# Three of the context loads of a fused perceiver block on ScalarE's DMA queue instead of SyncE's

## What was changed

The loads of k tiles 1, 3 and 5 leave SyncE's program and are issued by ScalarE, behind `par` and the identity and ahead of its first activation. Tiles 0, 2, 4, 6 and both halves of tile 7 stay on SyncE's queue, and so do x, the tables and all weights. Semaphores, destinations and everything that reads the tiles stay as they are.

```diff
             sp.dma_start(xs[:, :], x).then_inc(s_x, 16)
             ctx_v = ctx_in.rearrange("b (k p) n -> p k b n", p=P)
             raw_v = raw[:, :].rearrange("p (k b n) -> p k b n", k=KT, b=B)
-            for k in range(KT - 1):
+            for k in range(0, KT - 1, 2):
                 sp.dma_start(raw_v[:, k], ctx_v[:, k]).then_inc(s_ctx[k], 16)
             for h, cols in halves():
                 sp.dma_start(raw_v[:, KT - 1, :, cols], ctx_v[:, KT - 1, :, cols]).then_inc(s_ctx[KT - 1 + h], 16)
...
         def _(act):
             act.dma_start(par[:, :], params).then_inc(s_par, 16)
             act.dma_start(ident, consts[:, C_ID:C_ID + P]).then_inc(s_cst, 16)
+            ctx_v = ctx_in.rearrange("b (k p) n -> p k b n", p=P)
+            raw_v = raw[:, :].rearrange("p (k b n) -> p k b n", k=KT, b=B)
+            for k in range(1, KT - 1, 2):
+                act.dma_start(raw_v[:, k], ctx_v[:, k]).then_inc(s_ctx[k], 16)
```

## The computation

```python
def fake_quant(x, scale, zp):
    q = clip(round(x / scale + zp), 0, 255)
    return (q - zp) * scale

x = x + fake_quant(layernorm(x), s1, z1) @ fake_quant(ctx, s2, z2)   # (64,1024) @ (1024,1024), for each of 2 batches
x = x + attention(layernorm(x), Wq, Wk, Wv, Wo)
x = x + ffn(layernorm(x), qweight, scales, bias, lora_A, lora_B)
```

## The kernel as it stood

| | |
|---|---|
| time, median of 3 runs | 99.02 us (98.95 to 99.11) |
| the profiled execution: its own time | 99.45 us |
| the profiled execution: its span | 97.6 us |
| TensorE busy in matmuls | 79.3 us, 81% of the span |
| VectorE busy | 54.8 us, 56% |
| ScalarE busy | 30.5 us, 31% |
| DMA queue q1 (SyncE's and ScalarE's loads; the page gives one total) | 22.68 MB, 63.4% of 16 engines' span |
| the granted TensorE clock | full speed in all 40 slices |

### Profiler output for the unedited kernel

The page is one execution under the profiler, slowest core; times in us unless marked ns, Lnnn a source line. Parts: engine busy times, 40 slices in busy tenths (PEclk is TensorE's granted clock), DMA queues, the critical chain, the costliest instruction groups (busy, mean ns, idle before and its releaser), DMA issues.

```text
span 97.6 us, 1325 instructions
## 1 busy us (share of the span) xinstructions
PE 79.3 (81%) x520; PEld 48.1 (49%) x525; DVE 54.8 (56%) x120; ACT 30.5 (31%) x52; POOL 10.6 (11%) x8
## 2 busy tenths in 40 slices
PE   0000059999999999999999988899999999899970
PEld 0000034454346444446875645435444886698960
DVE  5287999985855502504380399942300088682971
ACT  3200540000207800002030057814999910841000
POOL 7940079300000000000000000000000000000000
PEclk9999999999999999999999999999999999999999
DMA  1999999999999999999999997000000000000032
GB/s 22 316 397 420 415 404 418 406 410 386 377 387 389 386 386 386 383 406 411 408 408 368 380 228 208 25 0 0 0 0 0 0 0 0 0 7 0 0 134 81
DMA packets 9445, 22.82 MB, mean 234 GB/s; under 512 B 736, under 2 KB 2400, under 8 KB 9440
## 3 DMA queue, kind: packets, MB, share of 16 engines
q1 hardware_dynamic: 9152, 22.68, 63.4%
q10 hardware_dynamic: 288, 0.07, 0.3%
HBM read 22.22 MB, written 0.52 MB: 233 GB/s over the span
## 4 chain that ended last, share of the span: by engine, by line
PE 73%; DVE 14%; DMA 4%; ACT 4%; issue 2%; DVEq 0%
PE bank L689 21%; PE bank L820 14%; PE bank L658 14%; PE bank L833 8%; DMA par<-params_dram 4%; PE bank L780 3%; PE bank L638 3%; DVE ctxq L550 3%; DVE rmax L548 3%; PE bank L683 2%; PE bank L841 2%; PE bank L753 2%; ACT ctxq L351 1%; ACT q L316 1%; DVE stats L456 1%
## 5 line engine op out<-in xcount | busy, mean ns | idle before, releaser
L475 DVE TENSOR_SCALAR ctxq<-raw,sc,par 128x1024 uint8<-128x1024 f32 (+1 forms) x18 | 13.8, 830 | 1.7 <-DMA raw<-ctx_dram 1.7
L820 PE MATMUL bank<-raw,turned 128*128 128x256 f32 (+1 forms) x48 | 14.0, 452 | 0.1
L689 PE MATMUL bank<-wq,nT 128*128 128x512 f32 x32 | 14.0, 594 | 0.0
L658 PE MATMUL bank<-ctxq,shift_parts 128*64 128x512 f16 x64 | 11.5, 444 | 1.1 <-ACT q1T L319 1.1
L820 PEld LDWEIGHTS bank<-raw,turned 128*128 128x128 f32 x48 | 9.0, 190 | 4.9 <-issue 3.8
L645 PE MATMUL bank<-identb,q 128*128 128x128 bf16 x8 | 1.0, 308 | 12.1 <-ACT q L316 12.1
L689 PEld LDWEIGHTS bank<-wq,nT 128*128 128x128 f32 x32 | 6.0, 190 | 7.3 <-issue 7.2
L689 PE MATMUL bank<-wkv,nT 128*128 128x256 f32 x32 | 8.7, 395 | 0.0
L366 ACT ACTIVATE qwf<-raw 128x1024 fp32r<-128x1024 int8 x8 | 7.7, 1039 | 0.0
L586 DVE TENSOR_TENSOR bF<-bTs,bF 32x1024 fp32r<-32x1024 f32 x2 | 2.4, 1218 | 9.3 <-ACT bF L369 9.3
L658 PE MATMUL bank<-ctxq,q1T 128*64 128x512 f16 x32 | 7.1, 440 | 0.0
(11 more groups left out here) (108 smaller groups left out, 104.5 us busy)
## 6 DMA issues: line engine op xcount, KB each, us to landing
raw<-ctx_dram SPq DMA_DIRECT2D x7, 1024.0 KB, 12.5
wq<-wqT_dram SPq DMA_DIRECT2D x4, 1024.0 KB, 15.4
raw<-woT_dram SPq DMA_DIRECT2D x4, 1024.0 KB, 14.0
wkv<-wkvT_dram SPq DMA_DIRECT2D x2, 1024.0 KB, 15.7
raw<-ctx_dram SPq DMA_DIRECT2D x2, 512.0 KB, 18.2
raw<-qwT_dram SPq DMA_DIRECT2D x1, 1024.0 KB, 18.0
xs<-x_dram SPq DMA_DIRECT2D x1, 512.0 KB, 4.1
raw<-bias_dram SPq DMA_DIRECT2D x1, 512.0 KB, 19.8
```

Source lines behind the costliest of these rows:

```text
L475: nc.vector.tensor_scalar(to[:, cols], src[:, cols], sc[:, 1:2], par[:, Z2:Z2 + 1], ALU.mult, ALU.add).then_inc(s_u8, 1)
L658: last = nc.tensor.matmul(XP[h][toks, :], lhsT(toks), ctxq[:, at0:at0 + HALF], start=(k == 0 and n == 0), stop=(k == KT - 1 and n == 2))
L689: last = nc.tensor.matmul(dst, nT[:, k, :], weight(k), start=(k == 0), stop=(k == KT - 1))
L820: last = nc.tensor.matmul(WOP[j][:, 0:n], cT[:, k, :], wo[:, k, at0:at0 + n], start=(k == 0), stop=(k == KT - 1))
```

## Timing with the edit

Slower: a run takes 1.6% more time than it did.

The changed kernel takes 100.68 us (median of 4 runs, 100.21 to 100.93), the kernel before 98.98 us beside it; the ratio is 1.0156, with a 95% interval of 1.0116 to 1.0196. That is slower, by about 1.6 us, twice the 0.8 us forecast; 1.0156 x 99.02 is 100.57 us, at the very top of the range given (98.9 to 100.6).

A forecast was written before the change was run, and what follows sets the result against it. The prediction took TensorE's cross product to set the pace where the change acts; 99.02 us plus a 0.76 us stall for tile 4 gave 99.8 us, range 98.9 to 100.6, with chances 0.08 faster, 0.24 same, 0.68 slower.

The forecast's parts named there:

- the 0.8 us forecast: Whole kernel: a slowdown of 0.76 us, from 99.02 to 99.8 us, all from TensorE stalling for tile 4.
- The two queues share the DMA engines about evenly: Tile loads: SyncE's and ScalarE's queues share evenly, so tile 4 lands only when both have moved 6.5 MB, at 20.41 us.
- Tile 4 is the late one: Cross product: tile 4 lands at 20.41 us, is ready at 21.95 after quantising, but TensorE wants it at 21.19.
- a lead of SyncE's queue as the way to no slowdown: Loads: SyncE's queue leads by a few hundred kilobytes, tile 4 lands before 19.65, no stall, 99.0 us; chance of same 0.24.
- the forecast's own 2.57 us for 1 MB: Tile loads: 1 MB takes 2.57 us, from tile 5 landing at 20.41 us and tile 6 at 22.98 before the change.
- not near 15: Tile loads: tiles 2 and 3 were forecast to arrive near 15 us, after tiles 0 and 1 near 10 to 11.
- one of 0.76 us for tile 4: Cross product: TensorE wants tile 4 at 21.19 us, it is ready at 21.95, so TensorE stalls by 0.76 us.
- TensorE takes 1.75 us for a tile: Cross product: 72 matmuls in 10.47 us, 145 ns each, 1.75 us for a k tile's twelve; dates demand for tile 4.
- TensorE sets the pace: Cross product, where the change acts: TensorE is the limit, with 72 matmuls back to back in 10.47 us from 14.21 us.
- nothing behind the cross product gave the stall back: After the stall: tiles 5 to 7 follow in TensorE's own pace and nothing later recovers the 0.76 us.
- The issues on ScalarE: ScalarE's start: three issues of about half a microsecond each fall in 4.71 us of idle time before its first needed activation.
- x wasn't late: Load of x: it has to share, but its statistics start at 6.12 us without waiting on it; if late, 100.5 us.

## Looking back

### Why the forecast had the direction right and the size at half

**The main cause.** The changed kernel is slower because tile 5, the last of the three on ScalarE's queue, lands at 22.4 us instead of 20.4, and TensorE stands still until it is quantised. With tile 5 alone put back on SyncE's queue the kernel took 99.41 us against 99.00 before and 100.68 as changed, so the late tile is about three quarters of the loss.

**The stall is not the loss.** TensorE stood 1.63 us ahead of tile 5, and that this equals the 1.6 us lost is chance. In that profile it was done with tile 4 at 22.36 us, 0.86 us before the kernel before began tile 5 (23.22): its product had started 0.35 us earlier and had reached its faster pace after three slow half tiles instead of four (a half tile is the six matmuls of one batch). It began tile 5 0.77 us later than before, and the two spans differ by that 0.8 us.

**The span follows tile 5.** In four profiles VectorE starts on tile 5 at 22.39, 23.21, 23.21 and 23.70 us (the changed kernel; the first activation ahead of the issues; the issues held back to 3.18 us; the identity in two halves), and the spans are 98.4, 99.2, 99.2 and 99.7 us: 76.0 us after that start in every one, although TensorE's stall ahead of tile 5 was anything from 1.42 to 1.90 us. That also bears on why the changed kernel's runs spread over 0.7 us: the same packets landed 0.8 us apart in two profiles.

**"The two queues share the DMA engines about evenly": the step that failed.** It was meant in bytes. They are about even in packets, one row of a transfer each: from 0 to 7 us SyncE's queue moved 369 packets and ScalarE's 328, but 1.45 MB against 0.23, since the 256 packets of the parameters and the identity stood ahead of ScalarE's tiles and each took a turn, as a row of 4 KB does. From 7 to 13 us, with equal rows on both, it was 321 packets and 1.21 MB against 326 and 1.27. By 12.15 us, when tile 1 landed, SyncE's queue had moved 2.51 MB and ScalarE's 1.30. Two runs show that it is the packets: with the identity's 128 packets moved to the other queue, both had moved 1.9 MB at 12.15 us, and tile 5 landed at 19.3 us; with the identity's bytes cut into twice the packets, SyncE's lead at 12.15 us grew from 1.21 MB to 1.75, and the kernel took 101.56 us. Issuing the three tiles 1.5 us later left tile 5 at 23.21 us, where it had landed in one of two profiles without that delay too.

The Trainium skill, DMA: Bandwidth & Descriptors, section Queues, rings and completion order, says that each DMA engine goes round the queues that have work and drains a whole packet of one before it switches, typically 9 to 17 descriptors (each moves one run of bytes). With the round the trace agrees: 326 rows against 321 where both queues had rows of 4 KB, and nearly even counts with very uneven bytes before that. The size of a turn differs here. In the changed kernel's trace, take all pairs of 4 KB rows that start between 7 and 20.5 us. Where two starts are 152 to 157 ns apart, about the time of one row, 469 pairs are of one queue and 1199 of both; where they are 308 to 313 ns apart, it is 990 and 393. At most other distances the two kinds are about as many. So an engine as a rule changed queue after every row, and the measurement decides.

**"Tile 4 is the late one": missed with it.** With SyncE's queue 1.2 MB ahead, tile 4 was there when VectorE came to it; it went from tile 3 to tile 4 without a pause at 17.27 us. Late were ScalarE's own tiles, 5.1 us apart (12.2, 17.3, 22.4 us) where one queue alone had brought a tile in 2.57. The forecast named a lead of SyncE's queue as the way to no slowdown; a lead of 1.2 MB only moved the lateness to the other queue. Nor does an even share make tile 4 the late one. Tile 2 would then land when both queues had moved 5 MB, by the forecast's own 2.57 us for 1 MB at 16.6 us and not near 15. In the run with the identity moved, where the bytes were even, VectorE waited 1.95 us and began tile 2 at 16.79, and TensorE stood 0.88 us for it. That this kernel took 99.81 us, just the 99.8 forecast, is chance: the stall forecast was one of 0.76 us for tile 4.

**"TensorE takes 1.75 us for a tile": a second, smaller miss.** That mean mixes two paces, as TensorE's timeline of the kernel before shows (each row begins a half tile; cut between):

```profile
14.21 1.07 PE L658 MATMUL bank<-ctxq,shift_parts 128*64 128x512 f16 x4 [1.11 <-ACT q1T L319]
...
15.49 1.07 PE L658 MATMUL bank<-ctxq,shift_parts 128*64 128x512 f16 x4
...
21.28 0.60 PE L658 MATMUL bank<-ctxq,shift_parts 128*64 128x512 f16 x4
...
21.92 0.60 PE L658 MATMUL bank<-ctxq,shift_parts 128*64 128x512 f16 x4
...
23.22 0.60 PE L658 MATMUL bank<-ctxq,shift_parts 128*64 128x512 f16 x4
```

The first half tiles started 1.28 us apart and the later ones 0.65, so TensorE wanted tile 4 at 21.92 us, not at 21.19, and tile 5 at 23.22. With tile 4 ready at 21.95, the forecast stall of 0.76 us would itself have been almost nothing. The direction came out right although the tile named was the wrong one, so it was in part luck, as was that the time fell just inside the range: the tile that made it is not in the sum.

**What held.** TensorE sets the pace up to tile 5, and nothing behind the cross product gave the stall back: from the wq product to the end both profiles take 66.29 us. The issues on ScalarE cost 1.69 us and fell into its idle time, which went from 4.71 to 2.62 us. x wasn't late: its statistics start at 5.75 us, 6.12 before. No rate was gained: 413 GB/s from 7 to 13 us, against 416 before. The Trainium skill, DMA: Bandwidth & Descriptors, section Issuing engines are not separate DMA queues, says that loads issued by several engines run on the same 16 DMA engines and interleave; those two rates agree.

**What stays open.** 0.4 us remain with only tiles 1 and 3 on ScalarE's queue, without a stall in the one profile taken. Whether lag in the issues has a small share is not settled either: with the issues 1.5 us later the kernel took 101.10 us, without 100.68 and 100.93, and SyncE's lead at 12.15 us was 1.55 MB against 1.21 and 1.39. Why the same packets land up to 0.8 us apart isn't shown either.

### What to carry to other kernels

When loads are split over two queues, count the packets ahead of each tile in its queue, not the bytes: a small load of one short row for each partition takes as many turns as 512 KB in 128 rows of 4 KB did here. Then work out for each tile, in the order of its use, when it lands and when it is wanted: a stream that one queue brings just in time, in the order of use, gained nothing from a second queue here (413 GB/s against 416) and had its order to lose. Take the consumer's demand from the start times of its rows at each tile, not from a mean over the stage.

### What the runs showed of the hardware

- Loads on two queues got about equal packets, not equal bytes: 369 and 328 packets, but 1.45 and 0.23 MB, in the first 7 us. With rows of 4 KB on both, the engines changed queue row by row: of rows that start one row's time (152 to 157 ns) apart, 1199 pairs were of different queues and 469 of the same.
- A DMA issue on ScalarE didn't wait for a table load and an activation ahead of it in its program: the issue started at 1.73 us, the table load at 1.67 and the activation at 2.96.
- TensorE's early matmuls of the cross product ran at half the pace of the later ones. The rows of the changed kernel for 14 to 16 and 18 to 20 us (busy us and instructions of each engine, then the granted clock, the DMA share and GB/s):

```profile
14.00:16.00 2.00, 2.00 (x12) 0.79 (x12) 2.00 (x3) 0.00 (x0) 2.00 (x1) 1.00 1.02 412
18.00:20.00 2.00, 2.00 (x22) 1.02 (x18) 2.00 (x4) 0.00 (x0) 0.00 (x0) 1.00 1.03 412
```

  Twelve matmuls against 22 in two busy microseconds, with 1.00 in the clock's column both times. The first 1.00 is not a reading: the trace's records of the granted clock begin at 17.62 us in the changed kernel and at 19.32 us in the kernel before, both with full speed (2.4 GHz), and in each that is where the faster pace begins; of the time ahead there is no record, so the full speed in all 40 slices of the page before holds from there on only. So the slow pace fits the lower level (1.2 GHz), which is inferred from the pace. Ahead of the rise TensorE had been at the cross product without a gap since 13.86 and 14.21 us. In the six changed kernels measured here the records begin anywhere from 16.96 to 19.50 us.
